# Row normalization of attention probabilities moved from GpSimd to VectorE in a fused decoder layer

**Profiler page.** How to read it: one execution, slowest core, us unless ns; L and a number is a source line. 1 busy time by engine, 2 the same in 40 slices (tenths; PEclk the granted TensorE clock), 3 DMA queues, 4 the chain that set the end, 5 groups by cost and what they waited for, 6 DMA issues and landing times.

```text
span 1014.7 us, 19668 instructions
## 1 busy us (share of the span) xinstructions
PE 894.3 (88%) x5990; PEld 751.6 (74%) x5992; DVE 706.5 (70%) x1726; ACT 631.5 (62%) x1827; POOL 493.1 (49%) x573
## 2 busy tenths in 40 slices
PE   6439899899999999999999899999879979998991
PEld 4326566578888888878887778778669979996771
DVE  3418899776676777667777877677777645795656
ACT  6428888668777776777767667666435534553325
POOL 1000100445434434344343777776557767777774
PEclk9769999999999999999999999999989988999996
DMA  8760010000000000000000032000347766872224
GB/s 278 300 246 12 10 32 0 12 11 12 12 5 9 10 10 10 0 10 11 12 11 2 22 100 89 22 25 24 110 125 213 220 178 180 220 203 73 53 52 114
DMA packets 86918, 77.07 MB, mean 76 GB/s; under 512 B 8768, under 2 KB 76736, under 8 KB 85952
## 3 DMA queue, kind: packets, MB, share of 16 engines
q1 hardware_dynamic: 78656, 59.43, 19.4%
q0 software_dynamic: 8192, 16.79, 6.0%
HBM read 38.44 MB, written 35.65 MB: 73 GB/s over the span
## 4 chain that ended last, share of the span: by engine, by line
PE 46%; issue 20%; POOL 13%; DVE 11%; ACT 9%; DMA 1%; DVEq 0%; ACTq 0%; POOLq 0%
POOL xs_rows L624 7%; PE PZ L1087 6%; PE PB L933 6%; PE PA L1079 6%; PE PU L1051 5%; PE PB L1113 4%; POOL pnorm L1453 3%; PE PA L1192 3%; PE PZ L1192 3%; PE PB L1172 3%; PE PU L1202 2%; PE PZ L1164 2%; ACT probs L1291 2%; PE PA L1164 2%; DVE nmx L1671 1%
## 5 line engine op out<-in xcount | busy, mean ns | idle before, releaser
L1291 ACT ACTIVATE probs<-PA,nmx 128x128 f32<-128x128 f32 x512 | 181.6, 368 | 149.6 <-DVE nmx L1671 149.1
L1453 POOL TENSOR_TENSOR pnorm<-probs,rec 128x512 f32<-128x512 f32 x128 | 134.2, 1048 | 221.5 <-DVE rec L1714 221.1
L630 POOL DMA_INDIRECT got<-y_rows,rows x128 | 125.4, 979 | 45.5 <-issue 37.5
L624 POOL DMA_INDIRECT xs_rows<-xall,rows x128 | 126.6, 989 | 42.2 <-issue 33.5
L1087 PE MATMUL PZ<-pT,kvtok 128*128 128x512 f32 x256 | 133.0, 601 | 13.1 <-DVE pT L1699 13.0
L933 PE MATMUL PB<-lat_hi,m_parts 128*128 128x256 f32 x492 | 139.5, 346 | 4.7 <-DVE lat_lo L1659 4.2
L1079 PE MATMUL PA<-kvT,qT 128*128 128x128 f32 x1024 | 135.0, 275 | 0.1
L1699 DVE COPY pT<-PB 128x512 f32<-128x512 f32 x128 | 88.2, 689 | 58.5 <-PE PB L1113 57.7
L1079 PEld LDWEIGHTS PA<-kvT,qT 128*128 128x128 f32 x1024 | 125.3, 191 | 0.6 <-issue 0.2
L1051 PE MATMUL PU<-oT_hi,n_parts 128*128 128x256 f32 x512 | 122.4, 302 | 1.1 <-DVE oT_lo L1677 1.0
L1671 DVE TENSOR_REDUCE nmx<-PA 128x4 f32<-128x512 f32 x128 | 87.5, 684 | 42.7 <-PE PA L1079 42.3
(11 more groups left out here) (254 smaller groups left out, 2067.3 us busy)
## 6 DMA issues: line engine op xcount, KB each, us to landing
xs_rows<-zero_rows SPq DMA_DIRECT2D x24, 512.0 KB, 5.4
xj<-xs_rows SPq DMA_DIRECT2D x48, 256.0 KB
y_rows<-yj SPq DMA_DIRECT2D x48, 256.0 KB, 2.8
xin<-in_x_dram SPq DMA_DIRECT2D x8, 256.0 KB, 3.5
raw<-in_ctx_dram SPq DMA_DIRECT2D x32, 64.0 KB, 2.3
raw<-xall SPq DMA_DIRECT2D x32, 64.0 KB, 2.1
xs_rows<-xall,rows POOLq DMA_INDIRECT x128
w<-in_L_ffn_gate_w_dram SPq DMA_DIRECT2D x2, 1024.0 KB, 6.5
```

What stands on the lines that cost most here:

```text
L624: pl.indirect_dma_start(xs_rows[g][:, :], bass.IndirectOffsetOnAxis(ap=rows[:, k, i:i + 1], axis=0), xall[:, i, :], None).then_inc(s_sc[g] ...
L630: pl.indirect_dma_start(got[:, i % GT * TOPK + k, :], None, y_rows[:, :], bass.IndirectOffsetOnAxis(ap=rows[:, k, i:i + 1], axis=0)).then_ ...
L1291: act.activation(pr[u % 2][:, c, :], psS[u % 2][:, c * P:c * P + P], ACT.Exp, bias=nmx[u % 2][:, c:c + 1], accum_out=sm[u % 2][:, c:c + 1] ...
L1453: pl.tensor_tensor(pn[u % 2][:, :, :], pr[u % 2][:, :, :], rec[u % 2][:, :].rearrange("p (c o) -> p c o", o=1).broadcast_to([P, 4, P]), AL ...
```

**Timings so far.**

| what | before |
|---|---|
| time, median of 3 runs | 1017.86 us (1016.45 to 1017.92) |
| the profiled execution: its own time, its span | 1016.51 us, 1014.7 us |
| PE busy | 894.3 us (88%) |
| DVE busy | 706.5 us (70%) |
| ACT busy | 631.5 us (62%) |
| POOL busy | 493.1 us (49%) |
| `pnorm` on POOL, 128 times | 134.2 us, 1048 ns each |
| `nmx`, `oT_lo`, `pT` on DVE, about 128 times each | 684, 681 and 689 ns each |
| share of `pnorm` in the chain that ended last | 3% of the span |
| share of `xs_rows` issue in that chain | 7% of the span |

**Reference program.**

```python
# x: (64, 64, 128) float32, ctx: (64, 64, 128) float32
x = _layernorm(x + _L0_attn_ref(x, ...), axis=-1)                # a selective scan ("mixer")
x = _layernorm(x + _L0_xattn_ref(ctx_1024, x, ...), axis=-1)     # 16 heads of width 64
x = _layernorm(x + _L0_ffn_ref(x, ...), axis=-1)                 # 32 experts, 4 per token
...
# inside _L0_xattn_ref; 64 queries and 128 keys per sequence
dots = jnp.einsum('bhid,bhjd->bhij', q, k) * scale
attn = jax.nn.softmax(dots, axis=-1)
out = jnp.einsum('bhij,bhjd->bhid', attn, v)
```

**Change tried.** The multiplication by the reciprocal leaves POOL's program and enters DVE's, directly behind the reciprocal of the same unit. Operands, sizes, buffers and the semaphores it waits for and raises stay the same. It holds for all 128 units.

```diff
@@ gpsimd: step
                 around(k, par, s)
                 n, p2, u, there = unit(k, par, s + 2)
-                if there:
-                    pl.wait_ge(s_rc, n + 1)
-                    at_least(pl, s_T, n - 1)
-                    pl.tensor_tensor(pn[u % 2][:, :, :], pr[u % 2][:, :, :],
-                                     rec[u % 2][:, :].rearrange("p (c o) -> p c o", o=1).broadcast_to([P, 4, P]), ALU.mult).then_inc(s_pn, 1)
                 if isinstance(k, int) and 11 <= k < AS:
                     some((2, 2, 2, 1, 2, 2, 1, 0)[s])
...
@@ vector: step
                     dve.wait_ge(s_P, n * 4 + 4)
                     at_least(dve, s_pn, n - 1)
                     dve.reciprocal(rec[u % 2][:, :], sm[u % 2][:, :]).then_inc(s_rc, 1)
+                if there:
+                    dve.wait_ge(s_rc, n + 1)
+                    at_least(dve, s_T, n - 1)
+                    dve.tensor_tensor(pn[u % 2][:, :, :], pr[u % 2][:, :, :],
+                                      rec[u % 2][:, :].rearrange("p (c o) -> p c o", o=1).broadcast_to([P, 4, P]), ALU.mult).then_inc(s_pn, 1)
                 if s == 5 and routed(k):
                     route_hot(k)
```

**After the run.** Slower: a run takes 0.65% more time than it did.

The kernel after the change takes 1024.13 us (median of 4 runs, 1022.93 to 1024.46), the kernel before 1017.89 us. The ratio is 1.0065 with a 95% interval of 1.0052 to 1.0078. The profiled execution took 1024.18 us, with a span of 1022.4 us (before: 1016.51 and 1014.7).

The account below looks back on a forecast made before the run. PE was taken as the attention's limit, busy 30.7 of 32 us per ordinary step. Ordinary steps win 3 us, two around 550 us lose 2, the last four win 3, the stage's end 1: net 5 won, 1013 us, range 1003 to 1022.

Parts of the forecast that it names:

- PE is the limit and the operation is free in slots without extra work: Attention slots without extra work: the new DVE operation fits in 0.92 us of idle time before the next maximum, costing nothing.
- The operation takes 0.68 us, 0.60 from start to start: Each attention unit: DVE gains one 128x512 operation as long as the same-size subtraction, 8 x 0.6 = 4.8 us per step.
- The normalization of the output rows is freed from GpSimd: Attention step, `x2s`: 1062 ns in the median, 312 at best; without POOL's `pnorm` it gives back up to 1.0 us.
- Earlier transposes add to what is won: Attention: PE's transposes get input some 0.5 us sooner; together with the freed `hot` and `x2s`, 0.3 us won per ordinary step.
- The comparison gives back up to 0.75 us: Attention step, `hot`: 1186 ns in the median, 424 at best; without POOL's `pnorm` it gives back up to 0.75 us.
- Two crowded steps around 550 us lose 2 us: Around 550 us DVE already has 26.6 of 32 us and PE only 29.0; 2 us lost in two steps.
- The four steps with transfers win 0.8 us each, and the stage's end 1 us: Last four steps: POOL at 24 us, transfers delay `pnorm` and PE; 3 us won in all, 1 us at stage's end.
- The strongest way to the other side: New operation waits for POOL's remaining operations, DVE limits crowded slots, steps lose 0.5 us or more: near 1025 us; slower: 0.25.

**Why the prediction was wrong.**

It forecast 1013 us, in a range of 1003 to 1022; the kernel took 1024.13 us against 1017.89.

**The main cause.** In the crowded end of each attention step VectorE's one-hot comparison (128x256, both inputs in SBUF) stands behind GpSimd's multiplication of the keys by the gain, and VectorE, now with three more operations in these slots, has no idle time left to hide it. The wait itself is hardly longer than it was behind GpSimd's normalization (1278 against 1186 ns in the median). That it was hidden before is argued from the 0.84 us of idle time that VectorE then had in these slots; no run took the wait away in the kernel before. With that multiplication held back until the comparison was done, and nothing else altered, the changed kernel took 1012.46 us, 0.9952 of the kernel before instead of 1.0065. The difference of 0.0113 is 11.5 us. With the multiplication cut to a quarter instead of held back, the ratio was 0.9974. The same hold in the kernel before moved nothing (0.9997). In the eight ordinary steps the hold gave back 6.9 us (262.1 to 255.2), and there the comparison is what it freed. Of the rest, 2.6 us came in the two steps with the ranking of tokens, where it also moved another GpSimd multiplication, `hit`, away from a normalization on VectorE.

**PE is the limit and the operation is free in slots without extra work: right.** VectorE's idle time before the row maximum shrank from 0.92 to 0.20 us and the slot kept its length (3.84 us between two maxima before, 3.83 after). With VectorE doing the normalization only in the five slots without crowding, the eight ordinary steps took 256.9 us against 256.2.

**The operation takes 0.68 us, 0.60 from start to start: nearly right.** It took 0.69 and about 0.61. Missing was that it needs its own reciprocal finished: from the start of one to the start of the other it is 0.17 to 0.21 us, where the next instruction used to follow in 0.06 to 0.11. Three of them in slots 5 to 7 cost 2.2 us and not 1.8.

**The normalization of the output rows is freed from GpSimd: right.** A pair of them took 1.46 us from start to next start before and 0.52 after, 0.94 us won where up to 1.0 was forecast.

**Earlier transposes add to what is won: not in the ordinary steps.** The normalized probabilities were ready 0.40 us sooner (0.89 us from the start of the reciprocal instead of 1.29), but PE had not waited for them: in the eight ordinary steps it stood for them never by more than 0.15 us, before and after, and in the three crowded slots its transposes followed the start of its product with the values by the same 1.57, 1.68 and 1.57 us in both kernels. What helped was room: VectorE's idle time ahead of the copy of the transposes fell from 0.84 to 0.20 us, and the new work took up these 0.64 us.

**The comparison gives back up to 0.75 us: this step failed.** I read its wait, correctly, as GpSimd's normalization running beside it, and took it for gone with that operation. But GpSimd's multiplication of the keys had been queued right behind the normalization. From the trace of the kernel before:

```profile
427.82 1.04 POOL L1453 TENSOR_TENSOR pnorm<-probs,rec 128x512 f32<-128x512 f32 x1 [2.97 <-DVE rec L1714]
428.02 1.12 DVE L1538 TENSOR_TENSOR hot<-iota_e,topf 128x256 f32 x1
428.81 1.46 POOL L1476 TENSOR_TENSOR kvn<-kvn,gain 128x512 f32<-128x512 f32 x1
```

With the normalization gone it starts as soon as its own input is there and falls on the comparison instead. Its median went from 1186 to 1278 ns. The prediction did name "what the key operations left on POOL still hold up", and put no number to it.

The sum for the crowded stretch, from row to row: 2.2 us added, 0.94 won, 0.64 of idle time taken up, and from the comparison's start to that of the next operation 1.45 instead of 1.27 us, 0.18 added. That makes 0.8 us; the stretch grew from 10.01 to 10.77 us, and the ordinary step lost 0.73 us (5.9 us in eight) where 0.3 won was forecast. With the comparison at its own length of 0.43 us the stretch was 9.92 us, and an ordinary step was 0.13 us shorter than before (255.2 against 256.2 us in eight).

**Two crowded steps around 550 us lose 2 us: right in sign.** They lost 1.0 us. **The four steps with transfers win 0.8 us each, and the stage's end 1 us: right for the first two steps, too much for the rest.** The first two won 0.9 each (66.8 to 65.0 us). The rest of the span, with the other two and the stage's end in it, took 1.3 us less, where 2.6 was forecast. **The first step of the attention** was given no term of its own and lost 1.2 us (29.6 to 30.8 us), as VectorE has the mixer's last normalization there besides.

**The strongest way to the other side** was given as 1025 us, with the new operation itself waiting for GpSimd. The time was close. What waited was mostly not the new operation (its median is 691 ns; the only two over 0.75 us, 1.66 and 1.52, stand beside `hit` in the steps with the ranking) but its neighbour in the same queue.

The Trainium skill, page "SBUF — State Buffer", section "Who interferes with whom", says that a VectorE instruction with two SBUF inputs contends with a GpSimd instruction that reads SBUF, that a copy, conversion or tensor-scalar operation can contend with GpSimd in a two-port mode, and that whichever is first has the shared ports for its whole length while the other is fully blocked. The traces agree for what waited on VectorE (they do not show the mode): the comparison took 0.43 us alone and 1.29 beside the multiplication, the row normalization 0.34 and 1.06, and a conversion of 8 values 0.16 and 1.26. They differ where GpSimd's instruction is a power of four values per partition, recorded with 1.02 us: twelve VectorE normalizations, with two SBUF inputs, began 0.18 to 0.86 us into one, and each took its usual 0.69. By that rule the whole question of the comparison was which GpSimd instruction would be running when it was issued, and not whether one particular instruction had left.

**What to carry to other kernels.**

When a wait is credited to an operation that a change takes away, look at what is queued behind that operation on its engine: it starts earlier and may take over the same wait. An operation moved onto a full stretch of an engine is paid for by its neighbours' waits for the other engine, so moving the load and keeping the remaining instructions of the two engines apart are one change. And price a move by slots: five of eight slots together cost 0.6 us in eight steps here, the three crowded ones decide.

**What the runs showed of the hardware.**

- **Even a tiny VectorE operation can be held.** A conversion of 8 values per partition took 1.26 us instead of 0.16 beside a 1.64 us multiplication on GpSimd. An operation with one input in PSUM was not held: the subtraction at 409.07 us took 0.67 us though GpSimd's `kvtok`, an addition of 128x512 values, began at the same time and took its usual 1.28.
- **A long record on GpSimd does not hold VectorE to its end.** The power of 128x4 values is recorded with 1.02 us. The normalization on VectorE began 0.18 to 0.86 us into it in twelve places of the full change and took its usual 0.69 in each. In the place below it began 0.77 us into it:

```profile
422.07 1.02 POOL L885 TENSOR_TENSOR a_rstd<-a_ve,mhalf 128x4 f32<-128x4 f32 x1
```

- **Indirect transfers issued by GpSimd did not hold it.** Among the 29 normalizations on VectorE from 582 to 700 us of the full change, 13 of them at the same time as the issue of such a transfer, the median is 691 ns and the longest 740.
- **A short stand of PE cost clock in some steps and not in others.** With the normalization on VectorE in the three crowded slots alone, PE stood 2.06 to 2.09 us without a matmul in six ordinary steps. In four of them its granted clock went to 0.50 (1.2 GHz) for about 3 us, in two it stayed at 1.00. After six stands of 1.78 or 1.79 us in the full change it stayed at 1.00. But it fell once after stands of 1.11 and 0.54 us when the multiplication of the keys was cut to a quarter, and 3.0 us in the mixer cost it in one execution and not in another. So part of a difference between two such kernels can be clock: of the 8.4 us by which the run with the three crowded slots alone exceeds the full change in eight steps, some 5 by the estimate from its steps with and without a fall (34.3 to 34.6 us against 33.2 or 33.3).
